# Cross-attention of a Perceiver block: softmax exponentials of key blocks 2 to 5 taken a group ahead under a running maximum, and blocks 2 to 7 turned by DMA

**Trace summary.** The page is one execution under the profiler, slowest core; times in us unless marked ns, Lnnn a source line. Parts: engine busy times, 40 slices in busy tenths (PEclk is TensorE's granted clock), DMA queues, the critical chain, the costliest instruction groups (busy, mean ns, idle before and its releaser), DMA issues. The chain is left out here.

```text
span 1994.7 us, 31120 instructions
## 1 busy us (share of the span) xinstructions
PE 1827.2 (92%) x9374; PEld 1496.1 (75%) x9374; DVE 1102.6 (55%) x2337; ACT 1086.1 (54%) x2217; POOL 577.4 (29%) x553
## 2 busy tenths in 40 slices
PE   9999898899898889998998998998988999999998
PEld 6787676677676678876776776776765688999997
DVE  3666676676676666676766766766656641000002
ACT  3204786786776873047768768768737442122111
POOL 0301433433433423014334334334463120000001
PEclk9999999899999999999999999999999999999999
DMA  8651644644634635616446346346310817477552
GB/s 248 213 190 53 131 103 95 131 93 107 131 87 106 131 112 194 204 48 133 95 103 135 86 106 139 84 108 128 97 50 2 315 52 263 185 262 263 213 185 66
DMA packets 415378, 271.52 MB, mean 136 GB/s; under 512 B 304837, under 2 KB 354117, under 8 KB 411200
## 3 DMA queue, kind: packets, MB, share of 16 engines
q1 hardware_dynamic: 411136, 262.02, 48.2%
q10 hardware_dynamic: 2880, 4.55, 0.7%
q0 software_dynamic: 1280, 3.93, 0.6%
HBM read 151.50 MB, written 45.81 MB: 99 GB/s over the span
## 5 line engine op out<-in xcount | busy, mean ns | idle before, releaser
L1246 PE MATMUL crs_ov<-crs_pt,crs_vh 128*128 128x512 f32 x1024 | 426.9, 419 | 125.1 <-POOL crs_pt L705 107.6
L695 POOL TENSOR_TENSOR crs_vl<-crs_vraw,crs_vh 128x512 fp32r<-128x512 f32 x128 | 166.5, 1301 | 821.2 <-ACT crs_vh L822 821.2
L1246 PEld LDWEIGHTS crs_ov<-crs_pt,crs_vh 128*128 128x128 f32 x1024 | 198.6, 194 | 206.6 <-issue 108.3
L1221 PE MATMUL crs_ring<-crs_kh,crs_ql 128*128 128x512 f32 x512 | 214.1, 418 | 0.3 <-DVE crs_kl L995 0.3
L1001 DVE CUSTOM_DVE_ANT_0 crs_more<-crs_ring,crs_maskb 128x512 f32<-128x512 f32 x256 | 173.1, 684 | 67.0 <-PE crs_ring L1221 67.0
L985 DVE SCALAR_TENSOR_TENSOR crs_pt<-crs_tp,crs_pt 128x512 fp32r<-128x512 f32 x232 | 159.3, 688 | 87.3 <-ACT crs_pt L798 87.1
L1246 PE MATMUL crs_ov<-crs_pt,crs_vl 128*128 128x512 f32 x512 | 204.8, 400 | 0.0
L1221 PE MATMUL crs_ring<-crs_kh,crs_qh 128*128 128x512 f32 x512 | 204.5, 399 | 0.0
L1221 PE MATMUL crs_ring<-crs_kl,crs_qh 128*128 128x512 f32 x512 | 204.4, 399 | 0.0
L787 ACT ACTIVATE crs_prob<-crs_prob,crs_nmax 128x512 f32<-128x512 f32 (+1 forms) x192 | 165.1, 863 | 62.9 <-DVE crs_nmax L1006 62.9
L995 DVE TENSOR_TENSOR crs_kl<-crs_ring,crs_kh 128x512 fp32r<-128x512 f32 x128 | 88.4, 691 | 176.8 <-ACT crs_kh L826 176.8
(11 more groups left out here) (298 smaller groups left out, 3829.9 us busy)
## 6 DMA issues: line engine op xcount, KB each, us to landing
moe_w<-in_L_ffn_w SPq DMA_DIRECT2D x48, 1024.0 KB, 12.7
v_scratch<-crs_more SPq DMA_DIRECT2D x64, 512.0 KB, 2.9
crs_vraw<-v_scratch SPq DMA_DIRECT2D x128, 256.0 KB, 2.9
ex_w<-in_L_ffn_w SPq DMA_DIRECT2D x16, 1024.0 KB, 13.5
crs_prob<-in_ctx SPq DMA_DIRECT2D x16, 512.0 KB, 4.5
crs_wo<-in_L_xattn_Wo SPq DMA_DIRECT2D x16, 512.0 KB, 4.1
moe_w<-in_L_ffn_sw SPq DMA_DIRECT2D x8, 1024.0 KB, 12.9
qry_wq<-in_L_xattn_Wq SPq DMA_DIRECT2D x16, 256.0 KB, 4.1
```

The lines of the kernel that those rows point to most:

```text
L695: nc.gpsimd.tensor_tensor(vl[:, n % VR, :, :], vraw[:, n % 2, :, :], vh[:, n % VR, :, :].bitcast(F32), ALU.subtract).then_inc(s["v_lo"], 1)
L1221: m = pe.matmul(ring[at % RING][:, :], a[:, t // RT, rows], w[:, n % KR, :], start=i == 0, stop=i == 2)
L1246: m = pe.matmul(ov[:, :], a[:, k // NC % VR, k % NC, :], w[:, k % PT, :], start=k == 0 and i == 0, stop=k == SCH - 1 and i == 2)
```

**Old kernel.**

| what | value |
|---|---|
| median of 3 runs | 1998.19 us (1994.07 to 1999.36) |
| the profiled execution: its time, and its span | 1996.58 us, 1994.7 us |
| TensorE busy, share of the span | 1827.2 us, 92% |
| VectorE, ScalarE, GpSimd busy | 1102.6, 1086.1, 577.4 us |
| mean granted TensorE clock (share of full speed) | 0.977 |
| one steady group, 484.6 to 520.0 us: ScalarE, VectorE, GpSimd busy | 32.36, 26.98, 11.48 of 35.40 us |
| the same, 520.0 to 556.0 us; clock in this stretch | 23.50, 20.00, 18.18 of 36.00 us; 0.92 |
| eight transposes of two chunks, from first start to the start of what follows | 490.48 to 491.27 us |
| matmuls after a gap in the same group, start to start | 519.99, 520.42, 520.84 us |
| matmuls before one, start to start | 480.54, 480.77, 480.99 us |
| DMA transposes of planes in the group: issue to landing, min/median/max | 3.0/4.3/4.8 us |
| DMA transposes in all | 84 + 84 |

**Computes.**

```python
q = (text_hidden @ Wq).reshape(B, T, 16, 128).transpose(0, 2, 1, 3)
k = (vision_tokens @ Wk).reshape(B, S, 8, 128).transpose(0, 2, 1, 3)
v = (vision_tokens @ Wv).reshape(B, S, 8, 128).transpose(0, 2, 1, 3)
k, v = jnp.repeat(k, 2, axis=1), jnp.repeat(v, 2, axis=1)
scores = jnp.where(mask, jnp.einsum('bhtd,bhsd->bhts', q, k) / scale, -jnp.inf)
attn = jnp.nan_to_num(jax.nn.softmax(scores, axis=-1), nan=0.0)
out = jnp.einsum('bhts,bhsd->bhtd', attn, v)
x = x + out.transpose(0, 2, 1, 3).reshape(B, T, 2048) @ Wo
```

**Modification.** All pieces are now two blocks wide. A running maximum is taken after block 3 and after block 5, beside that over all 8. The exponentials of blocks 2, 3 and of blocks 4, 5 of the next group are taken in this group, under those running maxima (chunk slots 20 to 23 and 28 to 31); one ScalarE instruction per group then makes the factors exp(running maximum - full maximum) times 2^15, which the plane copies take as their scale, and which the row sums are multiplied by. The planes of blocks 2 to 5 are made in slots 0 to 8. Block 2 is turned by DMA, no more by TensorE. Casts of chunks 8 to 19 stay split between ScalarE and GpSimd; of chunks 20 to 31 VectorE makes one in four and GpSimd the rest. The queue's order of transposes and value loads is fixed anew.

```diff
-    PIECES = {0: 1, 1: 1, 2: 1, 3: 1, 4: 2, 6: 2}
+    PIECES = {0: 2, 2: 2, 4: 2, 6: 2}
-    DMA_FROM = 3
-    ITEMS = (3, 4, 6)
+    DMA_FROM = 2
+    ITEMS = (2, 4, 6)
...
+    EXP_AT = {8: (6, 0), 10: (6, 1), 12: (6, 2), 13: (6, 3)}
+    NEXT_EXP_AT = {20: (2, 0), 21: (2, 1), 22: (2, 2), 23: (2, 3), 28: (4, 0), 29: (4, 1), 30: (4, 2), 31: (4, 3)}
+    HIGH_AT = {0: (2, 0), 1: (2, 1), 2: (2, 2), 3: (2, 3), 5: (4, 0), 6: (4, 1), 7: (4, 2), 8: (4, 3),
+               14: (6, 0), 15: (6, 1), 16: (6, 2), 17: (6, 3)}
+    ON_SCALAR = [k for k in range(TK, 5 * NC) if k % 2]
+    ON_VECTOR = [k for k in range(5 * NC, SCH) if k % NC == NC - 1]
+    ON_POOL = [k for k in range(TK, SCH) if k not in ON_SCALAR and k not in ON_VECTOR]
...
+                    turn_by_dma(b, u, 2)
+                    values_load(b, g - 1, 3, u)
+                    values_load(b, g - 1, 4, u)
+                    turn_by_dma(b, u, 4)
+                    values_load(b, g - 1, 5, u)
+                    values_load(b, g - 1, 6, u)
+                    turn_by_dma(b, u, 6)
+                    values_load(b, g - 1, 7, u)
+                    values_load(b, g, 0, u + 1)
...
+            def factors(u):
+                act.wait_ge(s["max_ready"], u * MAXES + MAXES)
+                act.activation(factor[:, :, 1:3], shift[:, :, :], ACT.Exp, bias=unit_log[:, 0:1]).then_inc(s["p_ready"], 1)
...
-                act.activation(plane(i, n, 0), probs_of(n, t), ACT.Copy, scale=UNIT).then_inc(s["a_done"], 1)
+                act.activation(plane(i, n, 0), probs_of(n, t), ACT.Copy, scale=factor[:, t, PIECE_OF[n]:PIECE_OF[n] + 1]).then_inc(s["a_done"], 1)
...
+                            if k in EXP_AT:
+                                exp_piece(u, *EXP_AT[k])
+                            if k in HIGH_AT:
                                 plane_high(b, u, *HIGH_AT[k])
+                            if k in NEXT_EXP_AT and not last:
+                                n_, t_at = NEXT_EXP_AT[k]
+                                exp_piece(u + 1, n_, t_at, MAX_COL[n_])
...
+                v.tensor_reduce(nmax[:, :, col], mx[:, :, 0:n + 1], op=ALU.max, axis=AX.X, negate=True).then_inc(s["max_ready"], 1)
+                if n == SB - 1:
+                    v.wait_ge(s["max_ready"], u * MAXES + 3)
+                    v.tensor_tensor(shift[:, :, :], nmax[:, :, 0:1].to_broadcast([P, QT, 2]), nmax[:, :, 1:3], ALU.subtract).then_inc(s["max_ready"], 1)
```

More of the change, by code:

```diff
@@ L350, in cross @@
     VST = 2
-    PIECES = {0: 1, 1: 1, 2: 1, 3: 1, 4: 2, 6: 2}
[L354 to L358, removed]
-    DMA_FROM = 3
-    ITEMS = (3, 4, 6)
+    PIECES = {0: 2, 2: 2, 4: 2, 6: 2}
+    BESIDE = {t: (2, t) for t in range(GRP * RT)}
+    BESIDE.update({7 + 2 * t: (4, t) for t in range(GRP * RT)})
@@ L363, in cross @@
+    BESIDE.update({15 + 2 * t: (6, t) for t in range(GRP * RT)})
+    DMA_FROM = 2
+    ITEMS = (2, 4, 6)
     TK = DMA_FROM * NC
-    DK = SCH - TK
     PLANES = 3
     UNIT = 2.0 ** 15
+    UNIT_LOG = 15 * 0.6931471805599453
     HALVES = QT * len(ITEMS)
     USES = [len(range(i, HALVES, PLANES)) for i in range(PLANES)]
-    GROUP_EXP = {0: ((1, 2),), 1: ((1, 3),), 2: ((2, 0), (2, 1)), 3: ((2, 2),), 4: ((2, 3), (3, 0)), 5: ((3, 1),), 6: ((3, 2),), 7: ((3, 3),),
-                 9: ((4, 0),), 10: ((4, 1),), 11: ((4, 2),), 12: ((4, 3),), 14: ((6, 0),), 16: ((6, 1),), 17: ((6, 2),), 18: ((6, 3),)}
@@ L373, in cross @@
[L373 to L377, removed]
+    LAST_MAX = {0: SB - 1, 2: 3, 4: 5, 6: SB - 1}
+    MAX_COL = {0: 0, 2: 1, 4: 2, 6: 0}
+    MAX_COUNT = (3, 1, 2)
@@ new lines, in cross @@
+    MAXES = 4
+    EARLY = (2, 4)
+    EXP_AT = {8: (6, 0), 10: (6, 1), 12: (6, 2), 13: (6, 3)}
+    NEXT_EXP_AT = {20: (2, 0), 21: (2, 1), 22: (2, 2), 23: (2, 3), 28: (4, 0), 29: (4, 1), 30: (4, 2), 31: (4, 3)}
+    HIGH_AT = {0: (2, 0), 1: (2, 1), 2: (2, 2), 3: (2, 3), 5: (4, 0), 6: (4, 1), 7: (4, 2), 8: (4, 3),
+               14: (6, 0), 15: (6, 1), 16: (6, 2), 17: (6, 3)}
+    LOW_AT = {1: (2, 0), 2: (2, 1), 3: (2, 2), 4: (2, 3), 6: (4, 0), 7: (4, 1), 8: (4, 2), 9: (4, 3),
+              15: (6, 0), 16: (6, 1), 17: (6, 2), 18: (6, 3)}
@@ L379, in cross @@
+    ON_SCALAR = [k for k in range(TK, 5 * NC) if k % 2]
+    ON_VECTOR = [k for k in range(5 * NC, SCH) if k % NC == NC - 1]
+    ON_POOL = [k for k in range(TK, SCH) if k not in ON_SCALAR and k not in ON_VECTOR]
     PIECE_OF = [i for i, k in enumerate(PIECES.values()) for _ in range(k)]
     NP = len(PIECES)
+    EXPS = QT * NP + 1
+    FACTOR = QT * (NP - 1) + 1
     MASKS = 4
@@ L435, in cross @@
         mx = t_.sb("mx", [P, QT, SB])
-        nmax = t_.sb("nmax", [P, QT])
+        nmax = t_.sb("nmax", [P, QT, 3])
+        shift, factor = t_.sb("shift", [P, QT, 2]), t_.sb("factor", [P, QT, NP])
+        unit_log = t_.sb("unit_log", [P, 1])
         rs = t_.sb("rs", [P, QT, NP])
@@ L517, in halves, with parts, done_by, exps_done @@
             return (u - b) * HALVES
+        def parts(b, u, mine):
+            return (u - b) * (TK + 2 * len(mine)) + b * SCH
+        def done_by(mine, k):
+            return 2 * len([i for i in mine if i <= k])
         def casts(b, u):
-            return (u - b) * DK
-        def cast_on_scalar(k):
-            return k % 2 == 1
+            return (u - b) * (2 * len(ON_POOL))
+        def exps_done(u, n, t):
+            at = {2: 0, 4: QT, 0: 2 * QT, 6: FACTOR}[n]
+            return u * EXPS + at + t + 1
         def planes_used(b, u, i):
@@ L739, in group @@
                         for q in range(NC):
-                            if not cast_on_scalar(n * NC + q):
+                            if n * NC + q in ON_POOL:
                                 pt_cast(b, u, n * NC + q)
@@ L780, in _, with exp_piece @@
         def _(act):
-            def exp_piece(u, n, t):
-                act.wait_ge(s["max_ready"], u + 1)
+            def exp_piece(u, n, t, col=0):
+                act.wait_ge(s["max_ready"], u * MAXES + MAX_COUNT[col])
                 if not (isinstance(u, int) and u == 0):
-                    act.wait_ge(s["inv_chain"], u * 3)
+                    act.wait_ge(s["inv_chain"], u * 4)
                 w = probs(t, n * BANK, (n + PIECES[n]) * BANK)
-                act.activation(w, w, ACT.Exp, bias=nmax[:, t:t + 1], accum_out=rs[:, t, PIECE_OF[n]:PIECE_OF[n] + 1]).then_inc(s["p_ready"], 1)
+                act.activation(w, w, ACT.Exp, bias=nmax[:, t, col:col + 1], accum_out=rs[:, t, PIECE_OF[n]:PIECE_OF[n] + 1]).then_inc(s["p_ready"], 1)
+            def factors(u):
+                act.wait_ge(s["max_ready"], u * MAXES + MAXES)
+                act.activation(factor[:, :, 1:3], shift[:, :, :], ACT.Exp, bias=unit_log[:, 0:1]).then_inc(s["p_ready"], 1)
             def exp_ahead(u, n, q):
@@ L810, in plane_high @@
                 i = half_of(n, t)
-                act.wait_ge(s["p_ready"], u * (QT * NP) + PIECE_OF[n] * QT + t + 1)
+                act.wait_ge(s["p_ready"], u * EXPS + FACTOR + (t + 1 if n == 6 else 0))
                 if not (isinstance(u, int) and u == 0 and i < PLANES):
                     act.wait_ge(t_ld[i % PLANES], planes_used(b, u, i))
-                act.activation(plane(i, n, 0), probs_of(n, t), ACT.Copy, scale=UNIT).then_inc(s["a_done"], 1)
+                act.activation(plane(i, n, 0), probs_of(n, t), ACT.Copy, scale=factor[:, t, PIECE_OF[n]:PIECE_OF[n] + 1]).then_inc(s["a_done"], 1)
             def values_high(u, n):
@@ L870, in first_part @@
                             exp_piece(u, 0, t)
-                        exp_piece(u, 1, 0)
-                        exp_piece(u, 1, 1)
                     for q in range(NC):
@@ L886, in first_part @@
                 if b:
+                    act.sem_inc(s["p_ready"], 1)
                     output_high(u)
@@ L901, in group @@
                     exp_piece(u, 0, 3)
-                    exp_piece(u, 1, 0)
-                    exp_piece(u, 1, 1)
-                else:
-                    for t in range(QT):
-                        exp_piece(u, 0, t)
+                    factors(u)
+                else:
                     for n in range(AHEAD):
+                        exp_piece(u, 0, 2 * n)
+                        exp_piece(u, 0, 2 * n + 1)
                         keys_high(R, n, op)
-                        exp_piece(u, 1, n)
+                    factors(u)
                 for n in range(SB):
@@ L915, in group @@
                                 pt_high(b, u, k)
-                            if k in HIGH_FIRST:
+                            if k in EXP_AT:
+                                exp_piece(u, *EXP_AT[k])
+                            if k in HIGH_AT:
                                 plane_high(b, u, *HIGH_AT[k])
[L918 to L922, removed]
+                            if k in NEXT_EXP_AT and not last:
+                                n_, t_at = NEXT_EXP_AT[k]
+                                exp_piece(u + 1, n_, t_at, MAX_COL[n_])
+                            if k in ON_SCALAR:
```

(75 more changed lines are left out.)

**Outcome.** Change in run time: +2.2%.

The changed kernel takes 2040.32 us (median of 4 runs, 2037.80 to 2043.34) against 1996.13 us before (4 runs): ratio 1.0221, 95% interval 1.0197 to 1.0246. It is 44 us slower.

A forecast was written before the change was run, and what follows sets the result against it. The prediction took TensorE to bound the kernel: of at most 108 + 21 + 22 = 151 us that can go, 78 us stay, a net of about 73 us from 1996.13 us, giving 1925 us, range 1880 to 1975.

The forecast's parts named there:

- The room to gain: On TensorE over the 14 steady groups: at most 108 + 21 + 22 = 151 us can go.
- waits for casts: TensorE waiting for cast chunks in the 14 steady groups: 107.6 us, about 7.7 us a group.
- slow matmuls: After a gap, TensorE matmuls start every 0.43 instead of 0.23 us: 1.5 us a group, 21 us in all.
- turns on TensorE: TensorE loses four chunk turns a group, 0.79 / 2 each: 1.6 us a group or 22 us.
- ScalarE is relieved by 6 to 8 us a group: ScalarE's busy stretch loses 10.4 us of exponentials and 2.4 us of copies, against added planes and casts: net 6 to 8 us.
- A new wait of 4 to 5 us near chunks 8 and 9: TensorE's new wait, 5 to 6 us a group with its slow matmuls: 14 x 5.6 = 78 us stay.
- Four planes at 1.06 us, then the low half, then 4.3 us of DMA: Block 2's turn within some 16 us of the group's start, the fourth plane waiting for the first one's buffer.
- The strongest way to the other side: ScalarE blocks on plane buffers and late value load; wait 13 us a group, time near 2025 us; chance of slower 0.12.

**Why the prediction was wrong.**

The main cause of the 44 us: block 2 turned by DMA puts eight wide planes in a row right behind the group's start, where the factors first exist, and three plane buffers can't carry them, since a buffer comes free only 9.5 to 13.4 us after its plane is begun. ScalarE, in its fixed order, stood 194.5 us before plane copies (46.4 before), and what stands behind them reached TensorE late. With five buffers the changed kernel took 1984.35 us instead of 2040.32, and the kernel before with five took 1981.82, so the loss was gone. With the exponentials taken ahead but block 2 still turned by TensorE, it took 1990.06 us against 1998.53 for the kernel before beside it. That there was also no gain with five buffers has a second cause, the queue's order: with the load of values 3 put ahead of block 2's transposes as well, the kernel took 1934.11 us.

Point by point:

- *The room to gain: 107.6 us of waits for casts, about 21 us of slow matmuls, 22 us of turns on TensorE.* The turns went as said: a group's time without waits fell by 1.4 us (1.6 forecast). The slow stretch didn't go: after the wait of 3.33 us at chunk 8 the granted clock was 0.50 of full speed (the level of 1.2 GHz) from 532.3 to 538.7 us and matmuls started 0.43 us apart, as it was before from 519.5 to 525.4 us after a wait of 2.86 us; over the span the clock fell from 0.977 to 0.968. The term was also too small: 13 matmuls of 0.43 instead of 0.23 us in either stretch are an estimated 2.6 us a group, not 1.5.
- *ScalarE is relieved by 6 to 8 us a group.* Nearly right: its busy time fell from 1086.1 to 1007.6 us, 78.5 / 14 = 5.6 us a group. But it stood 13.9 us a group before plane copies.
- *A new wait of 4 to 5 us near chunks 8 and 9, 5 to 6 us with its slow matmuls, is all that stays: 78 us.* This step failed. The wait at chunks 8 and 9 was 3.33 + 1.03 = 4.4 us, as forecast, but it is one of several. Chunks 4 and 5 waited 2.97 + 0.64 us, since their copies stand behind the blocked fourth plane; 2.2 us came at the group's start (0.65 + 0.23 + 1.35) and 0.97 + 0.70 us at chunks 16 and 17. All of TensorE's waits in a group were 11.9 us, against 7.9 before, where the forecast let 4 to 5 us stay.
- *Four planes at 1.06 us, then the low half, then 4.3 us of DMA, the fourth waiting for the first one's buffer.* The pieces were right (1.14, 1.28 and about 4.5 us), and so was which plane waits. What the sum left out is that VectorE, in its own order, comes to the first low half 3.8 us late: the work is 7 us and the trip was 10.8. With that low half one slot earlier the first transpose came only 1.1 us earlier and the kernel took 2037.50 us, since a query load in front in the queue then held it.
- *The strongest way to the other side: ScalarE blocks on plane buffers and on the late value load in turn, and the time ends near 2025 us.* The time is near that, for the first half of the reason: ScalarE waited 194.5 us for plane buffers, but only 12.8 us for value loads. The second half showed once the first was eased: 95.9 us of waits for value loads with five buffers, and 66.3 us with three buffers and the fourth plane moved back behind two copies (2044.56 us, no gain). This way was folded into a chance of 0.12 for slower.

So the sum erred in the price of obstacles that the forecast had seen. The idea behind the change is worth something once buffers and queue order fit it, but less than was hoped. 1934.11 us is near the forecast 1925, but the two more buffers help the kernel before as well; against that kernel with five buffers (1981.82) the gain is 2.2% by the ratios, some 45 us, where the forecast had 73.

What stays open: no run measures the load moved ahead with three buffers, so what the queue's order costs without more buffers is only argued, from the waits above. In the fastest run some 2.2 us a group of small waits stay at the group's start (0.65 + 0.23 + 1.36), beside ScalarE's four wide exponentials; that they cause them was not tested.

**What to carry to other kernels.**

Work that can begin only at a stage's start, and that passes through a few buffers, is priced by the buffers' round trip, with every engine's place in its own program in it: here 9.5 to 13.4 us where the work itself took 7. Before a transfer is moved earlier, read what stands in front of it and behind it in the issuing queue: here a load that needed nothing of the transposes was issued only behind them, and ScalarE waited 95.9 us for such loads. And a run that takes one wait away should be read for the next one: moving the blocked copy gave nothing, more buffers gave 56 us, and the queue's order then another 50. What helps the changed kernel should also be given to the one before: of the 3.1% that the buffers were worth, 1.0% had nothing to do with the change.

**What was not expected of the hardware.**

GpSimd's casts of one shape (128x512, float16 to float32) mostly took about 0.61 or about 1.6 us (350 and 40 of 420 in the changed kernel). All 40 of about 1.6 us overlapped a low half of planes on VectorE and ended 0.46 to 0.48 us after it, as if they had waited for it; of the 42 casts begun while a low half ran, 40 were of these. Three of them are at 529.59, 548.41 and 550.53 us (low halves at 529.47, 548.27 and 550.08 us, 1.28 to 1.57 us long); others, at 531.17 and 538.71 us, took 0.61 and overlapped no low half. The other way round, with five buffers the low half begun at 499.34 us, 0.16 us after a GpSimd subtraction of 2.38 us, took 3.31 us instead of 1.28. The Trainium skill, in "GPSIMD Engine Reference", section "Specifications", says that GpSimd shares its SBUF interfaces with VectorE, with contention where VectorE has two SBUF inputs; the low half has two, the exponentials and the high plane, and the overlaps agree. No run here separates it from other causes.
